# A one-hot comparison that reads PSUM, the opening context in a second bank, and the low half of x1 by TensorE and ScalarE

### What is the reference?

```python
# x: (32, 64, 64, 128); tokens of 128 channels, 4096 of them per image
x = x + conv(ln(x))                 # linear attention, 4 heads of 32
#   q, k, v = split(ln(x) @ w_qkv); q = softmax(q, channels of a head); k = softmax(k, tokens)
#   context = k^T v per head;  out = ln(q @ context @ w_out + b_out) * ln_scale
t = x + ffn(ln(x))                  # mixture of 8 experts, the best 2 of each token
#   logits = ln(x) @ router_w + router_b ; top 2, their softmax shares
#   out = sum over the two of share * (ln(x) @ expert_w[e] + expert_b[e])
```

### What does the change do?

- The low half of x1 was one VectorE subtraction (`t0 - x1h`). Now TensorE adds `-I @ x1h` onto the turned x1 in `t0` (a new float16 `minus_i`), and ScalarE copies the remainder to `x1l`. The four turns into `t0` are written as one accumulation group.
- The logits are no longer copied to SBUF: `max` and `max_index` read them in `t1`, the indices are written to `t1`, and the one-hot comparison reads them there, one slot earlier than before. The bank is given back after the one-hot instead of after the copy.
- For blocks 0 to 6 the context goes into `t1` instead of `t0`.
- Blocks 2 and 3 of the input are loaded ahead of the weights, two small weight rows are loaded from ScalarE's queue, most preparation steps of the expert weights are a slot later, and their small matmuls use `px`.
- The sequences of all phases are rewritten.

```diff
-EARLY_O, EARLY_K = 4, 10
+EARLY_O, EARLY_K, EARLY_C = 4, 10, 7
...
-PREPARE = dict(fold=3, largest=5, top=6, scale=7, raw=8, high=9, mix=9, low=10, use=11)
+PREPARE = dict(fold=4, cast=5, largest=6, top=7, scale=8, raw=9, high=10, mix=9, low=11, use=11)
...
     "main": dict(
-        pe=("experts.0.0 experts.0.1 x1t experts.1.0 q qt mixp experts.1.1 ket experts.2.0 x2t ctx o prepare experts.2.1 "
-            "cturn rout kt cv experts.3.0 experts.3.1"),
+        pe=("qt experts.0.0 mixp experts.0.1 experts.1.0 q x1t experts.1.1 experts.2.0 prepare sub1 x2t o ket rout "
+            "experts.2.1 ctx kt experts.3.0 cturn experts.3.1 cv"),
...
-PHASES = [(0, 'boot'), (4, 'fill'), (9, 'ramp'), (13, 'main'), (33, 'drain'), (41, 'tail')]
+PHASES = [(0, 'boot'), (3, 'fill'), (9, 'ramp'), (13, 'main'), (33, 'drain'), (41, 'tail')]
...
-        ctx_ps = t0[:, 0:P + 1]
+        logit = t1[:, 0:T * E].rearrange("p (t e) -> p t e", t=T)
+        top_i = t1[:, T * E:2 * T * E].bitcast(U32).rearrange("p (t e) -> p t e", t=T)
...
+        def ctx_ps(m):
+            return (t1 if m < EARLY_C else t0)[:, 0:P + 1]
...
+            def turn_open(dst, src, signal):
+                for t in range(T):
+                    last = mm(dst[:, tile_of(t)], src(t), ident[:, :], start=(t == 0), stop=(t == T - 1), is_transpose=True, skip_group_check=True)
+                last.then_inc(signal, 1)
...
-                take("t0", (S["csum"], m + 1))
+                take("t1" if m < EARLY_C else "t0", (S["csum"], m + 1))
...
+            def remain_x1(m):
+                pe.wait_ge(S["hi1"], m + 1)
+                if m == 0:
+                    pe.wait_ge(S["minus"], 1)
+                mm(t0[:, :], minus_i[:, :], x1h[:, m % XH, :], start=False, stop=True, skip_group_check=True).then_inc(S["sub1"], 1)
...
-                take("t1", (S["logit"], m + 1))
+                take("t1", (S["oh"], m + 1))
...
+            def rest1(m):
+                act.wait_ge(S["sub1"], m + 1)
+                nc.scalar.copy(x1l[:, m % XH, :], t0[:, :]).then_inc(S["lo1"], 1)
...
-            def split1(m):
-                dve.wait_ge(S["hi1"], m + 1)
-                v.tensor_tensor(x1l[:, m % XH, :], t0[:, :], x1h[:, m % XH, :], ALU.subtract).then_inc(S["lo1"], 1)
...
-                v.tensor_copy(logit[:, m % 2, :, :], t1[:, 0:T * E].rearrange("p (t e) -> p t e", t=T)).then_inc(S["logit"], 1)
...
-                    last = v.max(top[:, m % 2, t, :], logit[:, m % 2, t, :])
+                    last = v.max(top[:, m % 2, t, :], logit[:, t, :])
...
-                    last = v.max_index(top_i[:, r, t, :], top[:, r, t, :], logit[:, r, t, :])
+                    last = v.max_index(top_i[:, t, :], top[:, m % 2, t, :], logit[:, t, :])
...
                 v.tensor_tensor(oh12[:, m % 2, :, :, :], expert_no[:, :, :].rearrange("p (t k) e -> p t k e", t=T),
-                                top_i[:, m % 2, :, 0:2].unsqueeze(3).to_broadcast([P, T, 2, E]), ALU.is_equal).then_inc(S["oh"], 1)
+                                top_i[:, :, 0:2].unsqueeze(3).to_broadcast([P, T, 2, E]), ALU.is_equal).then_inc(S["oh"], 1)
```

More of the change, by code:

```diff
@@ L34 @@
 LN1, LN3, LN2 = 0, T, 2 * T
-EARLY_O, EARLY_K = 4, 10
+EARLY_O, EARLY_K, EARLY_C = 4, 10, 7
 WARM_UP = 16
 LAG = dict(
-    st1=0, xn1=1, x1t=1, hi1=1, lo1=1, q=8, kt=1, qmax=8, qsub=8, qexp=9, qsum=9, qr=9, qn=10, qt=10, qtc=10,
+    st1=0, xn1=1, x1t=1, hi1=1, sub1=1, lo1=1, q=8, kt=1, qmax=8, qsub=8, qexp=9, qsum=9, qr=9, qn=10, qt=10, qtc=10,
     kmax=1, bound=1, kexp=2, shrink=2, ket=2, ke=2, ctx=2, csum=2, rk=2, cn=2, cturn=2, cnt=2, cv=2, cm=2, mixp=3, mix=3,
-    o=10, st3=10, x2=11, st2=11, xn2=12, x2t=12, hi2=12, lo2=12, rout=12, logit=12, top=12,
-    topi=12, gap=12, oh=13, e2=12, e2p=13, r2=13, gb=13, gc=13, gate=13, experts=14, weigh=14, prod=14, prod3=14,
+    o=10, st3=10, x2=11, st2=11, xn2=12, x2t=12, hi2=12, lo2=12, rout=12, top=12,
+    topi=12, gap=12, oh=12, e2=12, e2p=13, r2=13, gb=13, gc=13, gate=13, experts=14, weigh=14, prod=14, prod3=14,
     sum3=15, pairs=15, ysum=15, y=15, store=16, finish=14,
 )
-PREPARE = dict(fold=3, largest=5, top=6, scale=7, raw=8, high=9, mix=9, low=10, use=11)
+PREPARE = dict(fold=4, cast=5, largest=6, top=7, scale=8, raw=9, high=10, mix=9, low=11, use=11)
 ALL_ON_DVE = 20
@@ L57 @@
     "boot": dict(
[L58 to L64, removed]
+        pe=("qt prepare experts.0.0 experts.0.1 experts.1.0 x1t sub1 ket x2t cv experts.1.1 experts.2.0 experts.2.1 cturn "
+            "kt mixp experts.3.0 rout ctx o experts.3.1 q"),
@@ new lines @@
+        act=("prod.0 prod.1 e2p e2 hi1 kexp hi2 rlog qexp nmean cnt rexp prod3 lo1 cn qtc prod.2 shrink prepare ke prod.3"),
+        pool=("qn sum3 gc prepare y xn2 gate ysum gap gb pairs xn1"),
+        dve=("oh st1.0 x2.0 weigh.0.0 st1.1 st3.0 prepare mix top r2 x2.1 weigh.0.1 finish.0 qmax kmax weigh.0.2 weigh.0.3 "
+            "x2.2 weigh.1.0 qr weigh.1.1 weigh.1.2 weigh.1.3 bound weigh.2.0 topi x2.3 cm weigh.2.1 qsum st2.0 weigh.2.2 "
+            "weigh.2.3 st3.1 weigh.3.0 qsub weigh.3.1 rk lo2 st2.1 csum weigh.3.2 finish.1 weigh.3.3"),
@@ L65 @@
     ),
     "fill": dict(
[L67 to L73, removed]
+        pe=("cv cturn mixp experts.0.0 q experts.0.1 qt x1t ket prepare sub1 experts.1.0 rout experts.1.1 o kt x2t ctx "
+            "experts.2.0 experts.2.1 experts.3.0 experts.3.1"),
@@ new lines @@
+        act=("prod.0 cnt prepare prod.1 kexp e2 e2p hi1 prod.2 qexp prod.3 rlog cn nmean lo1 rexp qtc ke hi2 prod3 shrink"),
+        pool=("gap xn1 gc qn y pairs gate ysum sum3 xn2 prepare gb"),
+        dve=("st3.0 st1.0 x2.0 weigh.0.0 qr weigh.0.1 st1.1 st3.1 x2.1 finish.0 weigh.0.2 qmax weigh.0.3 qsub weigh.1.0 "
+            "finish.1 x2.2 prepare weigh.1.1 lo2 kmax bound st2.0 r2 weigh.1.2 topi mix csum weigh.1.3 rk st2.1 weigh.2.0 "
+            "weigh.2.1 weigh.2.2 top weigh.2.3 weigh.3.0 cm x2.3 weigh.3.1 weigh.3.2 qsum weigh.3.3 oh"),
@@ L74 @@
     ),
     "ramp": dict(
[L76 to L82, removed]
+        pe=("qt experts.0.0 mixp q x1t experts.0.1 o x2t sub1 experts.1.0 experts.1.1 experts.2.0 ket rout kt experts.2.1 "
+            "ctx prepare cturn experts.3.0 experts.3.1 cv"),
@@ new lines @@
+        act=("qexp e2p qtc kexp prod3 prod.0 prod.1 hi1 shrink prepare hi2 lo1 ke rlog e2 cn nmean rexp prod.2 cnt prod.3"),
+        pool=("gb gate qn pairs ysum xn1 gc xn2 sum3 gap y prepare"),
+        dve=("mix weigh.0.0 weigh.0.1 x2.0 x2.1 weigh.0.2 weigh.0.3 weigh.1.0 x2.2 x2.3 qsum st2.0 weigh.1.1 qmax qr st1.0 "
+            "st1.1 weigh.1.2 st3.0 st3.1 lo2 weigh.1.3 st2.1 weigh.2.0 weigh.2.1 top weigh.2.2 qsub finish.0 kmax prepare "
+            "topi csum rk oh cm weigh.2.3 weigh.3.0 finish.1 weigh.3.1 r2 weigh.3.2 bound weigh.3.3"),
@@ new lines @@
+        act=("qtc prod.0 hi1 qexp kexp lo1 hi2 shrink e2p prod.1 ke rlog prod.2 rexp e2 cn nmean cnt prepare prod3 prod.3"),
+        pool=("qn xn1 xn2 gb pairs ysum prepare sum3 gc y gap gate"),
+        dve=("x2.0 x2.1 x2.2 x2.3 weigh.0.0 st1.0 weigh.0.1 weigh.0.2 mix weigh.0.3 weigh.1.0 qmax weigh.1.1 st2.0 qsub "
+            "weigh.1.2 st2.1 qsum weigh.1.3 st1.1 lo2 st3.0 prepare st3.1 weigh.2.0 finish.0 qr top weigh.2.1 topi r2 "
+            "csum rk weigh.2.2 oh weigh.2.3 kmax weigh.3.0 bound weigh.3.1 weigh.3.2 cm weigh.3.3 finish.1"),
@@ L92 @@
     ),
     "drain": dict(
[L94 to L100, removed]
+        pe=("experts.0.0 mixp qt sub1 experts.0.1 experts.1.0 x1t kt ket q x2t experts.1.1 experts.2.0 ctx o cturn "
+            "prepare experts.2.1 experts.3.0 rout cv experts.3.1"),
@@ new lines @@
+        act=("hi1 kexp qexp qtc prod.0 ke shrink prepare hi2 prod.1 lo1 e2p cn cnt prod.2 nmean rlog rexp prod3 prod.3 e2"),
+        pool=("qn xn2 gb pairs ysum gc prepare xn1 gate sum3 y gap"),
+        dve=("x2.0 weigh.0.0 kmax x2.1 weigh.0.1 x2.2 prepare weigh.0.2 finish.0 x2.3 mix weigh.0.3 st2.0 weigh.1.0 qsum "
+            "qmax weigh.1.1 qsub st2.1 weigh.1.2 qr weigh.1.3 weigh.2.0 csum r2 st1.0 rk lo2 weigh.2.1 st3.0 weigh.2.2 "
+            "st3.1 weigh.2.3 weigh.3.0 finish.1 top weigh.3.1 topi st1.1 bound cm weigh.3.2 oh weigh.3.3"),
@@ L101 @@
     ),
     "tail": dict(
[L103 to L109, removed]
+        pe=("x1t experts.0.0 sub1 q qt experts.0.1 experts.1.0 mixp prepare experts.1.1 ctx cv experts.2.0 cturn x2t o "
+            "experts.2.1 experts.3.0 rout ket experts.3.1 kt"),
@@ new lines @@
+        act=("e2p prod.0 shrink qtc prod.1 prod3 prepare hi2 prod.2 cnt cn qexp hi1 rlog ke e2 lo1 kexp nmean rexp prod.3"),
+        pool=("qn gb xn2 pairs gc sum3 ysum prepare gate gap y xn1"),
+        dve=("rk weigh.0.0 csum weigh.0.1 qsum x2.0 kmax weigh.0.2 weigh.0.3 x2.1 bound weigh.1.0 x2.2 weigh.1.1 weigh.1.2 "
+            "qmax x2.3 weigh.1.3 weigh.2.0 cm st1.0 r2 weigh.2.1 qsub st2.0 weigh.2.2 lo2 weigh.2.3 st3.0 st3.1 finish.0 "
+            "st2.1 prepare weigh.3.0 top weigh.3.1 topi weigh.3.2 st1.1 oh qr mix weigh.3.3 finish.1"),
```

(70 more changed lines are left out.)

### Where does the old version spend its time?

How to read it: one execution, slowest core, us unless ns; L and a number is a source line. 1 busy time by engine, 2 the same in 40 slices (tenths; PEclk the granted TensorE clock), 3 DMA queues, 4 the chain that set the end, 5 groups by cost and what they waited for, 6 DMA issues and landing times.

```text
span 469.6 us, 11055 instructions; the slowest of 8 cores (465.3 to 469.6 us)
## 1 busy us (share of the span) xinstructions
PE 402.8 (86%) x2714; PEld 260.3 (55%) x2714; DVE 420.9 (90%) x1562; ACT 334.7 (71%) x1064; POOL 358.8 (76%) x553
## 2 busy tenths in 40 slices
PE   6667678789999998999989999999999999988683
PEld 5445556666555655666656655555565555544321
DVE  2367769779999999999999999999989999999997
ACT  2366745458878778877879877777888776786763
POOL 6524724447888888889988888888979888786874
PEclk9589989789999999999999999999999999999998
DMA  5422101000111111100111111100000000010001
GB/s 140 102 73 58 53 18 45 22 1 1 47 47 47 45 47 47 45 28 22 45 47 47 45 47 47 45 25 24 24 24 25 23 24 22 29 43 24 24 26 64
DMA packets 12658, 18.93 MB, mean 40 GB/s; under 512 B 1459, under 2 KB 4531, under 8 KB 12596
## 3 DMA queue, kind: packets, MB, share of 16 engines
q1 hardware_dynamic: 12164, 18.04, 12.4%
q10 hardware_dynamic: 432, 0.20, 0.2%
HBM read 9.84 MB, written 8.39 MB: 39 GB/s over the span
## 4 chain that ended last, share of the span: by engine, by line
DVE 37%; PE 26%; issue 22%; ACT 10%; POOL 2%; DMA 1%; DVEq 1%; ACTq 1%; POOLq 0%
DVE acc L964 16%; PE t L319 6%; DVE st L805 5%; PE px L440 4%; ACT prod L572 3%; PE px L442 3%; PE px L441 3%; ACT x1h L471 3%; PE t L365 2%; DVE qmax L843 2%; DVE qsum L857 2%; DVE qe L849 2%; PE pq L402 2%; POOL xn L644 2%; DVE x L831 2%
## 5 line engine op out<-in xcount | busy, mean ns | idle before, releaser
L561 ACT ACTIVATE prod<-px,gate 128x128 f32<-128x128 f32 x512 | 146.2, 376 | 52.4 <-PE px L442 52.2
L440 PE MATMUL px<-we_h,x2h 128*128 128x512 f16 x256 | 97.1, 379 | 32.8 <-ACT prod L572 18.0
L964 DVE SCALAR_TENSOR_TENSOR acc<-px,gate,acc 128x128 f32<-128x128 f32 x324 | 110.0, 339 | 2.6
L442 PE MATMUL px<-we_h,x2l 128*128 128x512 f16 x256 | 97.4, 381 | 0.0
L441 PE MATMUL px<-we_l,x2h 128*128 128x512 f16 x256 | 97.2, 380 | 0.0
L696 POOL TENSOR_TENSOR prod<-prod 128x1280 f32<-128x1280 f32 (+1 forms) x31 | 84.0, 2710 | 1.7 <-ACT prod L561 1.7
L644 POOL TENSOR_SCALAR xn<-xa,nmean,rs 128x128 f32<-128x128 f32 x128 | 55.8, 451 | 36.3 <-ACT rs L521 36.3
L440 PEld LDWEIGHTS px<-we_h,x2h 128*128 128x128 f16 x256 | 24.9, 97 | 69.6 <-issue 54.9
L661 POOL TENSOR_SCALAR xn<-x,nmean,rs 128x128 f32<-128x128 f32 x128 | 55.7, 449 | 3.8 <-ACT rs L521 3.4
L402 PE MATMUL pq<-mix,qt 128*128 128x256 f32 x224 | 53.4, 381 | 0.0
L319 PE MATMUL t<-ident,xn 128*128 128x128 f32 x256 | 42.3, 290 | 8.5 <-POOL xn L644 5.9
(11 more groups left out here) (144 smaller groups left out, 962.8 us busy)
## 6 DMA issues: line engine op xcount, KB each, us to landing
xa<-in_x SPq DMA_DIRECT2D x32, 256.0 KB, 2.8
out<-acc SPq DMA_DIRECT2D x31, 256.0 KB, 2.1
prod<-in_L_ffn_expert_w SPq DMA_DIRECT2D x2, 512.0 KB, 8.5
out<-acc SPq DMA_DIRECT2D x2, 128.0 KB, 1.7
wq<-in_L_conv_w_qkv ACTq DMA_DIRECT2D x3, 64.0 KB, 4.2
wo<-in_L_conv_w_out SPq DMA_DIRECT2D x1, 64.0 KB, 9.2
bo<-in_L_conv_b_out SPq DMA_DIRECT2D x1, 64.0 KB, 8.9
ln_s<-in_L_conv_ln_scale SPq DMA_DIRECT2D x1, 64.0 KB, 9.7
```

The lines of the kernel that those rows point to most:

```text
L440: mm(bank, hi, we_h[:, w], start=True, stop=False)
L442: mm(bank, lo, we_h[:, w], start=False, stop=True).then_inc(S["exps" if half else "expv"], 1)
L561: last = af(prod[:, m % 2, e, tile_of(t)], unit_bank(m, 2 * t + 1)[:, e * P:(e + 1) * P], ACT.Copy, scale=gate[:, m % 2, t, HALF + e:HALF ...
L964: v.scalar_tensor_tensor(out=a, in0=unit_bank(m, 2 * t)[:, e * P:(e + 1) * P], scalar=gate[:, m % 2, t, e:e + 1], in1=x2[:, m % X2, tile_o ...
```

### How fast was the old version?

| what | value |
|---|---|
| the profiled execution, its own time / span of its slowest core | 471.29 us / 469.6 us |
| busy: PE, DVE, ACT, POOL | 402.8, 420.9, 334.7, 358.8 us |
| busy share: PE, DVE, ACT, POOL | 86%, 90%, 71%, 76% |
| slots from 150 to 300 us (L351 runs once a slot) | 12 (12.5 us each) |
| waits in 150 to 300 us: PE L440 for ACT prod L572 | 10.7 us in 10 waits |
| logit copy, L923, DVE | x32, 173 ns each |
| high half of x1, L471, ACT | x32, 585 ns each |
| one-hot, L944, in 200 to 300 us: least / median / most | 619 / 1018 / 1030 ns |

### What was predicted before the run?

VectorE was taken to set the steady pace, with TensorE the floor after the change. Gains of 12 us (steady part), 8 (drain) and 3 (opening) off 470 gave 447 us, range 436 to 459.

### Did it help?

Faster: a run takes 5.7% less time than it did.

The changed kernel takes 444.25 us (median of 4 runs, 444.18 to 444.36), the kernel before beside it 470.86 us; the ratio is 0.943 with a 95% interval of 0.9398 to 0.9462. The spans of the two profiled executions are 442.4 and 469.6 us.

The account below looks back on a forecast made before the run.

Parts of the forecast that it names:

- the mechanism of the one-hot: Steady part: GpSimd holds up VectorE's one-hot while both use SBUF operands alone; with a PSUM operand 0.82 us becomes some 0.2.
- the length of the new slot: Steady part: a slot falls from 12.5 to perhaps 11.9 us, TensorE's 11.7 plus bank waits.
- the VectorE sum: Steady part: VectorE loses 0.69 + 0.62 + 0.17, or 1.5 us of a slot, from 12.1 to 10.6.
- what bounds the new slot: Steady part: TensorE becomes the floor at 11.7 us, above GpSimd's 11.1, ScalarE's 10.7 and VectorE's 10.6.
- the split between the other stages: Outside the steady part: 8 us gained in the drain and 3 us net in the opening.
- the way to a slower kernel: TensorE stands still for chains through two shared banks, 1 us more a slot than VectorE's relief: 478 us; chance of slower 0.04.
- The steady part: Some 20 slots, each 0.6 us shorter, give 12 us.
- The drain: x1 has ended but VectorE is full: it saves 0.8 us a slot over some 10 slots, 8 us.
- The opening: First blocks: x1's turn no longer waits for the context sum, less a longer way for the low half; 3 us net.
- the second bank for the context: Opening: a bank of its own for the context takes away the wait of x1's turn behind the context sum.
- The longer way over TensorE and ScalarE: Opening: the low half of x1 takes a longer way through these engines, a loss of about 0.4 us a slot.

### Why was the prediction right, and where it was off?

I had forecast 447 us within 436 to 459; measured were 444.25 us. The direction, the mechanism of the one-hot and the length of the new slot were right; the VectorE sum, what bounds the new slot, and the split between the other stages were not.

**The main cause.** VectorE set the pace of the steady part, and the change takes two pieces of work off it. With the one-hot's indices moved to PSUM, and the one-hot right behind them, the kernel before went from 471.84 to 454.75 us. In the changed kernel, putting the indices back to SBUF gave 453.24 us, putting the subtraction for x1's low half back on VectorE 455.14 us, and both 468.23 us, against 444.25: 24.0 of the 26.6 us gained. Some 1 to 2 of the 24.0 us are TensorE's clock on the slowest core: between cores at like clock the loss is 22 to 23 us. The bulk of the gain is VectorE's relief, not the rewritten sequences, which stayed in those three kernels but for the steps put back (sequences made for the old steps might have lost a little less). That TensorE would stand still for the two shared banks, which I had named as the way to a slower kernel (478 us), did not happen in the steady part: it was busy 50.0 of 50 us.

**The one-hot.** I had said that it was long only because GpSimd's sum held it up, and would take some 0.2 us with a PSUM operand. It took 0.21 us in all 32 blocks, and with the indices put back 0.74 us, ending 0.08 us after the GpSimd instruction beside it. The Trainium skill ("SBUF — State Buffer", section "Who interferes with whom") has this contention for VectorE instructions with two SBUF inputs; by that rule, the runs agree, 0.21 against 0.74 us at the same place in the sequence.

**VectorE's sum.** I had counted 1.5 us off a slot, to 10.6 us. Its load fell from 12.36 us (145.5 of 150 us busy, slots of 12.74) to 11.44 (143.8 of 150, slots of 11.93), by 0.9. What was taken off is even more than I had counted: in the steady part the one-hot took 0.95 us, not the 0.82 of the whole kernel's mean, so it comes to 0.69 + 0.74 + 0.17, or 1.6 us. The step that failed is that all else would stay as it was; it grew by 0.7 us. The k bound, an instruction on one element a partition with both tensor operands in SBUF, went from 193 to 378 ns. Before, it began some 0.32 us into one of GpSimd's normalisations of 0.45 us; in the new sequence it mostly begins 0.04 us into one, and is held until that one ends. The search of indices in PSUM took 179 instead of 152 ns and its load of values 80 instead of 66, four of each a slot. From 150 to 300 us, before and then after:

```profile
L938 DVE FIND_INDEX8 top_i<-top,logit 128x8 uint32<-128x8 f32 x44 | 6.1, 152 | 0.0
L880 DVE SCALAR_TENSOR_TENSOR bound<-kmax,sigma,bound 128x1 f32<-128x1 f32 x10 | 1.9, 193 | 0.0
```

```profile
L952 DVE FIND_INDEX8 t<-top,t 128x8 uint32<-128x8 f32 x48 | 7.2, 179 | 0.0
L901 DVE SCALAR_TENSOR_TENSOR bound<-kmax,sigma,bound 128x1 f32<-128x1 f32 x11 | 4.2, 378 | 0.4
```

That names 0.35 of the 0.7 us; the rest is spread over many small rises and fewer overlaps, and is not settled. I had also taken a slot for 12.5 us, by a count of matmuls in a window, where the distance of like marks gives 12.74.

**The steady part.** Forecast were slots of 11.9 us and a gain of 12; measured were 11.93 us and 14.7, as the slot before was longer than I had counted. The reason I gave for 11.9, that TensorE becomes the floor, looked right in the trace, with TensorE busy 50.0 of 50 us, but does not stand alone: with four of 24 expert matmuls left out TensorE was busy 47.9 of 50 us and the slot still took 11.91. A chain that goes through VectorE, ScalarE and TensorE in turn has the same length, and VectorE is busy 47.8 of 50 us there. What holds that slot at 11.91 stays open; which step would have to shrink was not tried.

**The drain.** I had forecast 8 us there, 0.8 us a slot over ten slots; measured were 5.0, and in other slots. I took the one-hot's mean of 0.82 us for every stage. In the ordinary drain slots of before it already took 0.21 us, as it began just when GpSimd's instruction ended, and those slots gained nothing: they went from 10.1 to 10.3 us. The gain lies in the last few, where the one-hot of before stood still for up to 2.3 us beside GpSimd's sum. With the one-hot alone changed (operand and place) in the kernel before, the stretch behind block 31's k matmul shrank by 4.8 us, nearly all of it.

**The opening.** I had forecast 3 us net, from the second bank for the context. Up to block 13 the gain between the slowest cores was 7.5 us. Some 3.5 of it are TensorE's granted clock, a term that the forecast did not have: between blocks 8 and 13 it was at the lower level for 13.6 us on the slowest core before and for 3.4 us on the slowest after. Whether the change brought the clock up is not shown; six of eight cores had such a stretch there before, one of eight after. About 4 us remain. With the context back in the first bank the kernel took 444.77 us, 0.5 more, but between cores at like clock it lost 1.9 us by block 8 and still 1.9 at the end, so the bank was worth about that. The longer way over TensorE and ScalarE, which I had counted as a loss of about 0.4 us a slot, did not show as one: with the subtraction back on VectorE block 13 came 3.8 us later, part of it by the clock, and with the indices in SBUF as well 2.0 to 2.6 us later between cores at like clock. What the sequences, the earlier loads and the shifted preparation gave was not taken apart.

The forecast came out close in part by luck, because its misses cancel: the steady part and the opening gave 7 us more than I had said, half of that by the clock of one core, and the drain 3 less.
